# A two-layer transformer block on one core: the second stage's token products in two 16-bit parts with measured scales, and GpSimd's residual work spread over two units

**Trace summary.** One profiled execution on the slowest core, in us unless ns is written; L12 is line 12 of the kernel. 1 busy time (PEld: TensorE's weight loads), 2 busy tenths in 40 slices (PEclk: granted clock), 3 DMA queues, 4 the chain that ended last, 5 costly groups with the idle time before them and its releaser, 6 DMA issues.

```text
span 1040.7 us, 22104 instructions
## 1 busy us (share of the span) xinstructions
PE 917.2 (88%) x7744; PEld 427.6 (41%) x7744; DVE 852.5 (82%) x1204; ACT 674.3 (65%) x1300; POOL 358.8 (34%) x471
## 2 busy tenths in 40 slices
PE   4988899799999999999999999989869899796766
PEld 3443123232232232232232232223457688795555
DVE  6589899799999999999999999965447746756575
ACT  0222698698898898898899899887543244453112
POOL 2043798220220351220220220493627510323463
PEclk9999699899999999999999999998879999898888
DMA  7390000006101111110110110300002253243221
GB/s 183 106 152 31 19 9 2 14 7 185 31 17 23 30 24 17 30 30 10 31 32 8 31 33 6 67 7 6 2 21 72 86 173 113 85 141 89 62 61 61
DMA packets 92398, 54.83 MB, mean 53 GB/s; under 512 B 51254, under 2 KB 87958, under 8 KB 92310
## 3 DMA queue, kind: packets, MB, share of 16 engines
q1 hardware_dynamic: 80886, 43.46, 16.3%
q0 software_dynamic: 6912, 8.47, 2.8%
q10 hardware_dynamic: 4512, 1.67, 0.8%
HBM read 28.63 MB, written 22.54 MB: 49 GB/s over the span
## 4 chain that ended last, share of the span: by engine, by line
PE 49%; ACT 14%; issue 12%; DVE 12%; POOL 7%; DMA 2%; SPq 1%; ACTq 1%; DVEq 0%; POOLq 0%
PE ps L688 14%; ACT prob L1146 13%; PE ps L631 8%; PE ps L657 7%; PE ps L885 4%; DVE mxp L1432 3%; PE ps L566 2%; PE ps L911 2%; PE ps L577 2%; PE ps L970 1%; PE ps L786 1%; DMA yg<-y_slots,slots 1%; PE ps L541 1%; SPq L390 1%; DVE x L1745 1%
## 5 line engine op out<-in xcount | busy, mean ns | idle before, releaser
L1432 DVE TENSOR_REDUCE mxp<-ps 128x2 f32<-128x1024 f32 x512 | 596.1, 1216 | 18.1 <-PE ps L631 17.0
L1146 ACT ACTIVATE prob<-ps 128x512 f32<-128x512 f32 x1024 | 553.1, 595 | 85.3 <-PE ps L657 50.2
L688 PE MATMUL ps<-prob,vp 128*32 128x256 f32 x4096 | 333.4, 398 | 23.1 <-ACT prob L1146 10.0
L631 PE MATMUL ps<-kst,qst 48*128 48x512 f16 x1024 | 202.4, 393 | 16.6 <-DVE mxp L1432 10.4
L657 PE MATMUL ps<-qst,kst 50*128 50x512 f16 x1024 | 201.6, 387 | 6.7 <-ACT prob L1146 3.7
L688 PEld LDWEIGHTS ps<-prob,vp 128*32 128x32 f32 x4096 | 81.7, 108 | 191.2 <-ACT prob L1146 102.9
L631 PEld LDWEIGHTS ps<-kst,qst 48*128 48x128 f16 x1024 | 49.2, 93 | 232.1 <-issue 159.2
L657 PEld LDWEIGHTS ps<-qst,kst 50*128 50x128 f16 x1024 | 88.9, 95 | 51.9 <-ACT prob L1146 20.5
L1998 POOL TENSOR_SCALAR nms<-nmT 128x32 f32<-128x32 f32 x16 | 4.7, 296 | 201.2 <-DVE nmT L1443 201.1
L2047 POOL TENSOR_TENSOR att_u<-o_x,rec 128x256 f32<-128x256 f32 x16 | 9.9, 619 | 161.9 <-DVE rec L1456 161.6
L2024 POOL DMA_DIRECT2D qst<-nmp x120 | 62.8, 531 | 4.5 <-POOL nmp L2001 4.5
(11 more groups left out here) (272 smaller groups left out, 1169.3 us busy)
## 6 DMA issues: line engine op xcount, KB each, us to landing
xg<-x_slots SPq DMA_DIRECT2D x46, 128.0 KB, 2.1
y_slots<-ysb SPq DMA_DIRECT2D x46, 128.0 KB, 1.7
x_slots<-zero SPq DMA_DIRECT2D x10, 512.0 KB, 3.0
att_t<-att_u SPq DMA_DIRECT2D x248, 8.0 KB, 1.8
qst<-q_parts SPq DMA_DIRECT2D x96, 32.0 KB, 1.9
kst<-k_parts SPq DMA_DIRECT2D x24, 128.0 KB, 5.5
x<-x SPq DMA_DIRECT2D x4, 512.0 KB, 9.4
k_parts<-parts SPq DMA_DIRECT2D x8, 256.0 KB, 2.2
```

Source lines behind the costliest of these rows:

```text
L631: last = nc.tensor.matmul(ps[:, 2 * p + b, :], qst[rows, g, a, P * j:P * (j + 1)], kst[rows, GP * g + a, CH * m:CH * (m + 1)], start=True, ...
L688: last = nc.tensor.matmul(ps[VW * k:VW * (k + 1), 7, own], vp[:, g, t, k, :], prob[:, t % 2, k, own], start=t == 0 and half == 0, stop=t = ...
L1146: nc.scalar.activation(prob[:, t % 2, k, :], ps[:, banks[(G * t + k) % len(banks)], :], ACT.Exp, scale=exp_scale).then_inc(p_s, 1)
L1432: nc.vector.tensor_reduce(own, ps[:, 2 * p:2 * p + 2, :], AX.X, ALU.max).then_inc(mx_read, 1)
```

**Timings so far.**

- median of three runs: 1047.13 us (1042.9 to 1047.72)
- the profiled execution: 1042.52 us, of which the span of its instructions is 1040.7 us
- busy: PE, DVE, ACT, POOL: 917.2, 852.5, 674.3, 358.8 us
- setup and projections: to about 110 us
- 16 attention units: about 110 to 750 us
- shared expert, router, sort: about 750 to 830 us
- routed tiles, then layer 1: about 830 us to the end

**Computes.**

```python
h = layernorm(x) * (1 + cb) + sb                       # 2048 x 256
probs = softmax(h @ router_w.T)                        # 8 experts
top2 of probs, normalised to sum 1                     # who computes the token, and its share
moe    = sum over the token's 2 experts of share * (silu(h @ gate_w[e]) * (h @ up_w[e])) @ down_w[e]
shared = silu(h @ s_gate_w + s_gate_b) * (h @ s_up_w + s_up_b) @ s_down_w + s_down_b
x = x + gb * (moe + shared)                            # gate_w[e]: 256 x 176, s_gate_w: 256 x 352
```

**Patch.**

1. The high and the low parts of the shared and routed gate and up weights, of the router's weights and of the tokens (`hT_hi`, `hT_lo`, `th`, `tl`) become float16. The down weights and the hidden values stay as they were. Number and shape of TensorE's products stay the same.
2. So that float16 holds them, weights and tokens are multiplied by powers of two, which GpSimd works out from sums of squares: over the routed weights in u = 5 and 6, over the shared and router weights in u = 7, with a sum over the partitions and a round trip through DRAM (`totals`). The powers, the scaling of shifts, biases and shared weights follow in u = 8, the split of the shared weights in u = 9.
3. The routed weights are split by GpSimd, in four pieces in u = 10 and 11, into a staging tile, and moved over the raw weights by a transfer each. ScalarE's and VectorE's copies of them are gone.
4. ScalarE undoes the scales in its activations (a scale register), loaded by three register loads ahead of unit 14; for the down products the gate row is multiplied by the inverse (`gates_of`).
5. `residual`: of its second half three tiles stay ahead of the loop, four go behind `gate_attention(0)`, one behind `add_attention(0)`.

```diff
-        rw_hi, rw_lo = new("rw_hi", [P, KT, E], F32R), new("rw_lo", [P, KT, E], F32R)
+        rw_hi, rw_lo = new("rw_hi", [P, KT, E], F16), new("rw_lo", [P, KT, E], F16)
...
-        gu_raw, gu_lo = at("gu_raw", [P, E, KT, 2, I], F32, early), at("gu_lo", [P, E, KT, 2, I], F32R, early)
-        gu_hi = at("gu_hi", [P, E, KT, 2, I], F32R, p_reg)
+        gu_raw = at("gu_raw", [P, E, KT, 2, I], F32, early)
+        gu16 = gu_raw[:].rearrange("p e k n i -> p (e k n i)").bitcast(F16)
+        gu_stage = at("gu_stage", [P, GU_STAGES, 2, 2, GW], F16, k0)
...
-        hT_hi = at("hT_hi", [P, NC, KT, CH], F32R, k2)
-        hT_lo = at("hT_lo", [P, NC * KT * CH], F32R, q_reg)
+        hT_hi = at("hT_hi", [P, NC, KT, CH], F16, k2)
+        hT_lo = at("hT_lo", [P, NC * KT * CH], F16, q_reg)
...
                     sp.wait_ge(sc_ps, G * MT * (NU - NG + 1))
+                    sp.wait_ge(gu_in, 16 * len(GU_PIECES))
                     load_down(ffw_in[2])
...
+            act.wait_ge(sized_s, 1)
+            undo_shared, undo_router, undo_experts = (act.alloc_register(n) for n in ("undo_shared", "undo_router", "undo_experts"))
+            act.reg_load(undo_shared, undo[0:1, OF_SHARED:OF_SHARED + 1].bitcast(I32))
+            act.reg_load(undo_router, undo[0:1, OF_ROUTER:OF_ROUTER + 1].bitcast(I32))
+            act.reg_load(undo_experts, undo[0:1, OF_EXPERTS:OF_EXPERTS + 1].bitcast(I32))
             unit(NU - 2, False, 1)
...
-            act.wait_ge(ffw_in[1], 16 * 2 * KT)
             act.wait_ge(pv_s, MT * NU)
-            gate_up_rounded(0)
-            gate_up_rounded(1)
             router_exp(2)
...
-                if n in (1, 2):
-                    act.wait_ge(att_s, NU)
-                    gate_up_rounded(n + 1)
...
-                if n == 10:
-                    gate_up_rest(1)
...
-                if n == 9:
-                    gate_up_rest(3)
...
-            residual(NT // 2, NT)
+            residual(NT // 2, TPC * 3 - 1)
...
+            def squares_of(raw, n, col, first):
+                then(nc.gpsimd.tensor_tensor(squares[:, 0:n], raw, raw, ALU.mult))
+                while n > 1:
+                    half = n // 2
+                    then(nc.gpsimd.tensor_tensor(squares[:, 0:half], squares[:, 0:half], squares[:, half:2 * half], ALU.add))
+                    if n % 2:
+                        then(nc.gpsimd.tensor_tensor(squares[:, 0:1], squares[:, 0:1], squares[:, n - 1:n], ALU.add))
+                    n = half
+                dst = reach4[:, col:col + 1]
+                then(nc.gpsimd.tensor_copy(dst, squares[:, 0:1]) if first
+                     else nc.gpsimd.tensor_tensor(dst, dst, squares[:, 0:1], ALU.add))
...
+            def totals():
+                then(nc.gpsimd.tensor_reduce(total1[:], reach4[:], AX.C, ALU.add))
+                pool.dma_start(total_d, total1[:]).then_inc(totals_moved, 16)
+                pool.wait_ge(totals_moved, 16)
+                pool.dma_start(size[:], total_d.to_broadcast([P, 4])).then_inc(totals_moved, 16)
+                pool.wait_ge(totals_moved, 32)
...
+            def split_experts(i):
+                lo, hi = GU_PIECES[i]
+                raw = gu_raw[:, lo:hi].rearrange("p e k n i -> p e (k n i)")
+                stage = gu_stage[:, i % GU_STAGES]
+                if i >= GU_STAGES:
+                    pool.wait_ge(gu_in, 16 * i)
+                then(nc.gpsimd.tensor_scalar(raw, raw, size[:, OF_EXPERTS:OF_EXPERTS + 1], None, ALU.mult))
+                then(nc.gpsimd.tensor_copy(stage[:, :, 0, :], raw))
+                then(nc.gpsimd.tensor_tensor(stage[:, :, 1, :], raw, stage[:, :, 0, :], ALU.subtract))
+                pool.dma_start(gu16[:, 2 * GW * lo:2 * GW * hi], stage.rearrange("p e a n -> p (e a n)")).then_inc(gu_in, 16)
...
             def down_gated():
                 pool.wait_ge(ffw_in[2], 32)
+                gates_of(OF_EXPERTS)
...
                 gate_attention(u)
                 if u == 0:
                     zeros()
-                if u == 5:
-                    shared_rounded()
-                if u == 6:
-                    router_constants()
-                    sort_tables()
+                    residual(TPC * 3 - 1, NT - 1)
+                if u in (5, 6):
+                    for i in range(2):
+                        squares_of_experts(2 * (u - 5) + i)
+                if u == 7:
+                    squares_of_shared()
+                    squares_of_h()
+                    totals()
+                if u == 8:
+                    sizes()
+                    shared_scaled()
+                if u == 9:
+                    shared_split()
+                    router_constants()
+                if u == 10:
+                    split_experts(0)
+                if u == 11:
+                    split_experts(2)
...
                 add_attention(u)
                 pool.wait_ge(att_s, u + 1)
+                if u == 0:
+                    residual(NT - 1, NT)
+                if u == 9:
+                    sort_tables()
+                if u in (10, 11):
+                    split_experts(2 * (u - 10) + 1)
```

More of the change, by code:

```diff
@@ L52 @@
 GU_PIECES = ((0, 2), (2, 4), (4, 6), (6, E))
+GU_STAGES = 2
+TOP_UNIT = 2.0 ** 13
+SPLIT_UNIT = 2.0 ** 23
+OF_H, OF_SHARED, OF_ROUTER, OF_EXPERTS = range(4)
 EPS = 1e-5
@@ L117, in build @@
         rw = new("rw", [P, KT, E])
-        rw_hi, rw_lo = new("rw_hi", [P, KT, E], F32R), new("rw_lo", [P, KT, E], F32R)
+        rw_hi, rw_lo = new("rw_hi", [P, KT, E], F16), new("rw_lo", [P, KT, E], F16)
+        reach4, size, undo, whole = (new(n, [P, 4]) for n in ("reach4", "size", "undo", "whole"))
+        total1 = new("total1", [1, 4])
         bg, bu = new("bg", [P, ST]), new("bu", [P, ST])
@@ L1181, in _ @@
                 nc.scalar.activation(sig[0:rows, n % 2, :], ps[0:rows, n % 2, :], ACT.Silu,
-                                     bias=bg[0:rows, s:s + 1]).then_inc(sig_s, 1)
+                                     bias=bg[0:rows, s:s + 1], scale=undo_shared).then_inc(sig_s, 1)
                 act.wait_ge(t_s, n + 1)
@@ L2073, in router_constants @@
             def router_constants():
+                pool.wait_ge(small_in, 16 * 2)
+                then(nc.gpsimd.tensor_scalar(rw[:], rw[:], size[:, OF_ROUTER:OF_ROUTER + 1], None, ALU.mult))
                 nc.gpsimd.tensor_copy(rw_hi[:], rw[:]).then_inc(tables_s, 1)
                 pool.wait_ge(tables_s, 1)
-                nc.gpsimd.tensor_tensor(rw_lo[:], rw[:], rw_hi[:].bitcast(F32), ALU.subtract).then_inc(tables_s, 1)
+                nc.gpsimd.tensor_tensor(rw_lo[:], rw[:], rw_hi[:], ALU.subtract).then_inc(tables_s, 1)
             def sort_tables():
@@ new lines, in squares_of_h @@
+            def squares_of_h():
+                pool.wait_ge(mcol_ready, 2)
+                then(nc.gpsimd.tensor_tensor(whole[:], mcol[0][:, 6:10], mcol[0][:, 6:10], ALU.mult))
+                then(nc.gpsimd.tensor_scalar(whole[:, 0:2], whole[:, 0:2], 2.0, None, ALU.mult))
+                then(nc.gpsimd.tensor_scalar(whole[:, 2:4], whole[:, 2:4], 2.0 * D, None, ALU.mult))
+                then(nc.gpsimd.tensor_tensor(whole[:, 0:2], whole[:, 0:2], whole[:, 2:4], ALU.add))
+                then(nc.gpsimd.tensor_tensor(reach4[:, OF_H:OF_H + 1], whole[:, 0:1], whole[:, 1:2], ALU.add))
@@ new lines, in totals, with to_power @@
+            def totals():
[4 more added lines that the diff above has]
+                pool.wait_ge(totals_moved, 32)
+            def to_power(dst, n):
+                then(nc.gpsimd.tensor_scalar(whole[:, 0:n], dst, SPLIT_UNIT, None, ALU.mult))
+                then(nc.gpsimd.tensor_tensor(dst, dst, whole[:, 0:n], ALU.add))
+                then(nc.gpsimd.tensor_tensor(dst, dst, whole[:, 0:n], ALU.subtract))
@@ new lines, in gates_of, with shared_scaled @@
+            def gates_of(col):
+                then(nc.gpsimd.tensor_scalar(gate_unit[:], rows0[:, GB, :], undo[:, col:col + 1], None, ALU.mult))
+            def shared_scaled():
+                for raw in (sg_raw, su_raw):
+                    then(nc.gpsimd.tensor_scalar(raw[:], raw[:], size[:, OF_SHARED:OF_SHARED + 1], None, ALU.mult))
+                gates_of(OF_SHARED)
+                gated(sd_raw[:, 0:ST - 1, :], P)
+                then(gated(sd_raw[0:S_ROWS[-1], ST - 1:ST, :], S_ROWS[-1]))
```

94 lines of the change are left out of this document (53 added, 41 removed).

**After the run.** Run time went down by 1.0%.

The changed kernel takes 1032.54 us (median of 15 runs, 1030.64 to 1037.17) against 1043.9 us for the one before (15 runs on the same chips). The ratio is 0.9899, 95% interval 0.9883 to 0.9915: about 11 us faster (11.4 by the medians, 10.5 by the ratio). The forecast was 1032 us. Its profiled execution took 1033.77 us (span 1031.9) against 1042.52 (span 1040.7).

The account below looks back on a forecast made before the run. VectorE's 32 maxima bound each attention unit; afterwards no engine is full. Terms -7.2 + 0.5 + 0.6 - 1.7 - 2.6 - 2.3 = -12.7 us gave 1029.8 from the profiled 1042.52; with the median's level uncertain it said 1032, range 1022 to 1043.

Parts of the forecast that it names:

- The residual: Attention unit 2: spreading GpSimd's residual tiles removes TensorE's stall, split to split 38.5 us for 45.8; -7.2 us.
- u = 5, 6: GpSimd's squares of the routed weights, 19.5 us per unit, stay within room and slack of GpSimd; 0 by a narrow margin.
- u = 7: GpSimd's shared and router squares, sum and transfers: 21.0 us, 0.4 over the 3.0 us slack; +0.5 us, from 0 to 8.3.
- rival D: Sum over the partitions ahead of unit 9's maxima is dear by the call; slower, 1054 or 1058 at 25 us; chance 0.05.
- Down weights: Ahead of unit 15: `gates_of` between the down weights' load and their product adds its whole length; +0.6 us.
- Router products: TensorE's router batches: 24 products take 1.5 us instead of 3.22, counting only in the second batch; -1.7 us.
- Copies: ScalarE's two copies ahead of the third router exponential go whole; -2.6 us, the other two copies 0.
- Subtractions: VectorE's last two removed subtractions, end of the shared expert ahead of `sort(1)` and the last hidden values; -2.3 us.
- Wide products: TensorE's shared and routed products already pass a column a cycle, so 16 bits give no more; 0, at most 6.7 us.
- the prediction's own sign of being wrong: Wrong if unit 9's wait exceeds 3 us, unit 2 still stalls, or the routed tiles change their pace.
- Rival A: TensorE gains too from quicker 16-bit products and sooner clock recovery, some 6 us more: 1026; chance 0.15.
- rival C: Savings behind the attention are absorbed, as where GpSimd's adding into `h_tmB` coincided with a long `hid_lo`: 1037; chance 0.08.

Follow-up runs that it names:

- totals_twice: Changed kernel with GpSimd taking the sum over partitions and its two transfers a second time in unit 7; 1042.43 us in one run.
- spread_alone: Kernel before the change with only GpSimd's residual work spread as in the change; 1036.61 us, ratio 0.9929 to the kernel before.
- copies_back: Changed kernel with two 128x1408 copies put back on ScalarE ahead of the third router exponential; 1033.23 us, ratio 0.9891 to the kernel before.
- row_for_sum: Changed kernel with a copy of one partition's row in place of the sum over the partitions; 1030.55 us in one run.
- pad40: Changed kernel with 40 more writes of a 128x4 tile on GpSimd in unit 12; 1032.11 us, ratio 0.9866 to the kernel before.
- adds_late: Changed kernel with GpSimd's two additions for the last four token tiles waiting for the last batch's choice; 1029.22 us, ratio 0.9834 to the kernel before.
- after: The profile of the changed kernel itself; its profiled execution took 1033.77 us, span 1031.9.

**Why the prediction was right, and where it was not.**

- *The residual, -7.2*: right to a tenth in the profile, mechanism included; alone on the chip the ratio gives 7.4, between 4 and 11.
- *u = 5, 6, 0*: right. A square takes 2.53 us for 1408 elements, less than the 3.2 worked out for two inputs, perhaps because both are the same tile.
- *u = 7, +0.5*: 21.1 us for 21.0. The stall was at most 0.2: the slack is 3.2 us, not 3.0. The prediction took 7.7 us from a split to the products that wait for it; in totals_twice it was 7.45 (457.49 to 464.94). The same run shows that the slack ends there. The sum over partitions took 0.68 us for the 1.06 taken; rival D would have needed 14. By the Trainium skill, "GPSIMD Engine Reference", section 3.2, the estimate was 0.5 us: near, and the cost does go by the columns more than by the call.
- *Down weights, +0.6*: `gates_of` took 0.92 us and TensorE's wait grew by 0.88, but in spread_alone, without `gates_of`, it was 3.74 already. Against that profile the term is 0.2 us; the rest goes with when the load lands.
- *Router products, -1.7*: a term mis-sized, right in kind as far as the exponential. The 24 took 0.80 us for 3.22, 0.03 us each where the prediction took 0.06 from the sort: 2.4 us less. copies_back and spread_alone, which have the same copies, differ by 2.3 at the exponential (68.14 for 70.41).
- *Copies, -2.6*: 1.1 to 2.7 at the exponential, 0 to 1.2 at the end (copies_back). The step that failed is "the two ahead of the exponential go whole".
- *Subtractions, -2.3*: mis-sized, 0 to 1.6.
- *Wide products, 0*: wrong. The step that failed is "it looks like a fixed step, which another type need not change", and the prediction's own sign of being wrong came, since the routed tiles changed their pace. The products lost 0.0145 us each of the 0.018 and 0.014 of the 0.015. The tiles take 138.0 to 139.6 us for 140.1 and 140.6, some 1.5 us of the 3.9 that 276 products give; the waits between them keep the rest. Rival A, in part.
- *Behind the attention*, rival C's mechanism was there and hit `cmp2B`, not `hid_lo`: against spread_alone, what was gained from unit 15 to the exponential (3.5 us in the profile) was given back by 2.7 from there to the slots.
- *The tail, not in the sum*: +4.55 us in the profile, by GpSimd's closing drain of 11.52 us for 6.62.

So beyond the stall's 7.2 us the sum had 5.5, and the change brought 3 to 4 by the medians and ratios, an amount that their intervals don't tell from nothing (spread_alone), and not with the terms of the sum. The forecast of 1032 was right in its largest term. In the others it was right by cancelling, and so by luck. The level was a choice too: the sum gave 1029.8 from the profiled execution, and 2.2 us were put on because the median of three runs lay at 1047.13; over 15 runs that median is 1043.9, from which the sum gives 1031.2. That the two smaller savings were forecast whole, 4.9 us, and the quicker products and the tail not at all, is an error that the total hides.

Open: what makes GpSimd's closing drain 4.9 us longer. It is not the sum over partitions (row_for_sum), not 40 more instructions (pad40), and nothing that the others moved on ScalarE, VectorE or SyncE; it is as long in all of them. The transfers that the change adds to GpSimd's queue (the four of the split weights and the two of the sums) were not taken out; two more of the latter leave the drain at 11.52 (totals_twice). adds_late has a shorter tail, 5.56 us, with the same drain: there VectorE's last addition ended 6.5 us behind the drain's start, in after 4.9. All profiles have it; whether each unprofiled run does isn't shown.

**What to carry to other kernels.**

Price a removed instruction where the chain ends, not where it stood: some 2 us were saved at the exponential, and in the profile a half-clock stretch and a blocked comparison took most of them back. Look for GpSimd's long work on SBUF beside VectorE's short work before counting anything behind it, since a shift of 1.4 us (798.85 to 800.22) can decide whether one instruction or two are caught; moving the GpSimd work behind the critical choice was worth 3 us and more. Measure a change's largest part alone: it confirmed the forecast where the total could not. And when the end of the span moves without a row of work, look at the closing instructions of each engine for the one that ends last.

**What the runs showed of the hardware.**

- Some of VectorE's instructions on SBUF are held until GpSimd's beside them ends: comparisons of 0.42 us took 3.13 and 2.44 beside additions of 2.35 and 2.41, and four normalisations (one wide operand) 10.37 for 1.41 beside a subtraction of 8.79.
- GpSimd's sum over the partitions of 128x4 takes 0.68 us; a transfer from its queue that it waits for 1.95 us to DRAM, 2.9 us back to 128 partitions.
- At full clock float32r products take 0.232 us (512 columns) and 0.162 (352), 16-bit ones 0.2175 and 0.148; 24 products of 8 columns took 3.22 us as float32r and 0.80 as 16-bit.
- GpSimd's closing drain took 6.62 us in the kernels without the scales and 11.52 in those with them; in the latter it ended the program, 4.6 us later against the last addition.
